# Mixing tokens batch by batch on the two row halves of TensorE

## What was changed

Each batch is mixed by itself: an even one with stationary and moving operand on partitions 0 to 63, an odd one on 64 to 127, so that a matmul has 64 rows and 64 moving columns, and there are 24 in place of 12 for a chunk. The even and the odd half of a chunk go to different banks, 256 columns of each. The tile of matrices is half as wide and needs no zeros, so GpSimd's clearing of it and the wait on that are gone. A chunk now holds two banks (three pairs of banks and a reuse of them in the order `MB`), and `LATER` says which eviction a chunk waits for. `mixed_hi` and `mixed_lo` read both banks and write the same `ha_hi` and `ha_lo` as before.

```diff
-        mix = qk_land[:, 1].rearrange("p c h u i -> p (c h u i)")[:, 0:NP * P].rearrange("p (n k) -> p n k", n=NP)
+        mix = qk_land[:, 1].rearrange("p c h u i -> p (c h u i)")[:, 0:NP * T].rearrange("p (n t) -> p n t", n=NP)
...
-        mix_hi, mix_lo = v_hi_t, v_lo_t
+        mix_hi, mix_lo = v_hi_t[:, :, 0:T], v_lo_t[:, :, 0:T]
...
-        MB = [TB[0]] + GB + [YB[1]]
+        MB = [TB, GB, TB, YB, GB, SB, GB, YB]
...
+        def mixed_rows(c):
+            return banks[:, MB[c][0]:MB[c][1] + 1, 0:NP * T].rearrange("p h (n t) -> p n h t", n=NP)
+        def by_pair(t):
+            return t.rearrange("p (n h t) -> p n h t", n=NP, h=2)
...
-                sp.wait_ge(mix_zeroed, zeroed)
...
-                    sp.dma_start(mix[h * T:h * T + T, b // 2, h * T:h * T + T], mix_w[a, :, :])\
+                    sp.dma_start(mix[h * T:h * T + T, b // 2, :], mix_w[a, :, :])\
...
-                pool.memset(mix, 0.0).then_inc(mix_zeroed, 1)
...
+            LATER = {2: 0, 4: 1, 6: 4, 7: 3}
...
-                    if c >= len(MB):
-                        pe.wait_ge(h_hi, blk * NC + (c - 3))
-                        pe.wait_ge(h_lo, blk * NC + (c - 3))
+                    if c in LATER:
+                        pe.wait_ge(h_hi, blk * NC + (LATER[c] + 1))
+                        pe.wait_ge(h_lo, blk * NC + (LATER[c] + 1))
                     for p in range(NP):
-                        w = slice(p * P, p * P + P)
-                        mm = three(banks[:, MB[c % 4], w], ha_hi[:, c, w], ha_lo[:, c, w],
-                                   mix_hi[:, p, :], mix_lo[:, p, :], True, True)
+                        for h in range(2):
+                            r, w = slice(h * T, h * T + T), slice(p * P, p * P + P)
+                            mm = three(banks[:, MB[c][h], p * T:p * T + T], ha_hi[r, c, w], ha_lo[r, c, w],
+                                       mix_hi[r, p, :], mix_lo[r, p, :], True, True)
...
                 mix_tokens(i + 1, (1, 2))
                 pe.wait_ge(y_copied, k.batch + 1)
                 mix_tokens(i + 1, (3,))
+                pe.wait_ge(h_hi, k.batch + NC + 3)
+                pe.wait_ge(h_lo, k.batch + NC + 3)
                 turn_y(k, 0)
-                mix_tokens(i + 1, (4, 5))
+                mix_tokens(i + 1, (4,))
+                pe.wait_ge(y_copied, k.batch + 2)
+                mix_tokens(i + 1, (5,))
                 turn_y(k, 1)
                 mix_tokens(i + 1, (6, 7))
...
-                    copy(ha_hi[:, c, :], banks[:, MB[c % 4], :]).then_inc(h_hi, 1)
+                    copy(by_pair(ha_hi[:, c, :]), mixed_rows(c)).then_inc(h_hi, 1)
...
-                    minus(ha_lo[:, c, :], banks[:, MB[c % 4], :], ha_hi[:, c, :]).then_inc(h_lo, 1)
+                    minus(by_pair(ha_lo[:, c, :]), mixed_rows(c), by_pair(ha_hi[:, c, :])).then_inc(h_lo, 1)
```

More of the change, by code:

```diff
@@ L257, in build @@
         ids_landed = sem("ids_landed")
-        mix_zeroed = sem("mix_zeroed")
         warm_zeroed = sem("warm_zeroed")
@@ L334, in load_tokens, with load_mix @@
                     sp.dma_start(x_nat[:, p, :], x_pairs[blk, :, p, :]).then_inc(x_landed[h], 16)
-            def load_mix(blk, zeroed):
-                sp.wait_ge(mix_zeroed, zeroed)
+            def load_mix(blk):
                 for b in range(BB):
@@ L341, in load_mix, with load_x @@
                     h = b % 2
-                    sp.dma_start(mix[h * T:h * T + T, b // 2, h * T:h * T + T], mix_w[a, :, :])\
+                    sp.dma_start(mix[h * T:h * T + T, b // 2, :], mix_w[a, :, :])\
                       .then_inc(mix_landed, 16)
-            def load_x(blk, zeroed):
+            def load_x(blk):
                 load_tokens(blk)
-                load_mix(blk, zeroed)
+                load_mix(blk)
             sp.dma_start(idm[:, :], ids_mix).then_inc(ids_landed, 16)
@@ L352, in _ @@
             sp.wait_ge(ids_landed, 16)
-            load_mix(0, 1)
+            load_mix(0)
             sp.dma_start(ida[:, :], ids_adapter).then_inc(const_landed, 16)
@@ L389, in _ @@
             sp.wait_ge(vt_done, NC)
-            load_x(1, 2)
+            load_x(1)
             fill_wo(POS_O0, range(6, NWO), 0)
@@ L435, in iteration @@
                                                  "the branch is taken only where i + 2 is a block")
-                        load_x(blk, i + 3)
+                        load_x(blk)
                     fill_wo(k.pos + POS_O, range(NWO), i + 1)
@@ L471, in softmax @@
                 pool.tensor_tensor(pr, pr, wide(row_inv[:, :], P), ALU.mult).then_inc(sm_probs, 1)
-            def zero_mix():
-                pool.memset(mix, 0.0).then_inc(mix_zeroed, 1)
             for j in range(2):
@@ L486, in _ @@
             softmax(NC - 1)
-            zero_mix()
             def iteration(i, last):
```

## The computation

```python
def _L0_cond_ref(x, condition, weights):     # x: (32, 64, 1024), weights: (16, 64, 64)
    W = weights[condition]
    return jnp.einsum('bct,bcd->bdt', x, W)
...
x = x + _L0_attn_ref(_L0_cond_ref(x, itok_B_0_15, L0_cond_weights), Wq, Wk, Wv, Wo)
x = x + _L0_ffn_ref(_L0_cond2_ref(x, L0_cond2_weight, itok_B_1_14), gate_w, gate_b, w1, b1, w2, b2)
```

## Baseline

| | |
|---|---|
| median of three runs | 2500.5 us (2498.91 to 2506.13) |
| span of the profiled execution | 2502.1 us |
| TensorE matmuls busy | 2248.4 us, 90% |
| VectorE busy | 1446.6 us, 58% |
| ScalarE busy | 1048.0 us, 42% |
| GpSimd busy | 401.8 us, 16% |
| mean granted TensorE clock | 0.946 of full speed |

### Profiler output for the unedited kernel

One profiled execution on the slowest core, in us unless ns is written; L12 is line 12 of the kernel. 1 busy time (PEld: TensorE's weight loads), 2 busy tenths in 40 slices (PEclk: granted clock), 3 DMA queues, 4 the chain that ended last, 5 costly groups with the idle time before them and its releaser, 6 DMA issues.

```text
span 2502.1 us, 35638 instructions
## 1 busy us (share of the span) xinstructions
PE 2248.4 (90%) x11394; PEld 1889.8 (76%) x11394; DVE 1446.6 (58%) x1737; ACT 1048.0 (42%) x1378; POOL 401.8 (16%) x243
## 2 busy tenths in 40 slices
PE   9998999998959999999797999999895898798968
PEld 7776877877849887777695878777785786577957
DVE  5665788764625668865352465886544357743523
ACT  3334555532523545543233254554333326631431
POOL 3451143410000023330000002443000000000000
PEclk9998999999979989999898988999997899998989
DMA  4224555422416545522231654552223257822312
GB/s 151 75 67 145 185 185 185 144 68 94 135 54 221 187 143 185 185 89 81 67 115 58 212 187 140 182 182 89 92 88 109 68 194 247 284 75 78 118 53 76
DMA packets 91473, 331.23 MB, mean 132 GB/s; under 512 B 13284, under 2 KB 13284, under 8 KB 89188
## 3 DMA queue, kind: packets, MB, share of 16 engines
q1 hardware_dynamic: 87524, 311.26, 37.4%
q0 software_dynamic: 3712, 16.78, 1.8%
HBM read 319.61 MB, written 8.39 MB: 131 GB/s over the span
## 4 chain that ended last, share of the span: by engine, by line
PE 61%; issue 12%; DVE 12%; ACT 6%; POOL 5%; DMA 3%; DVEq 0%; ACTq 0%; SPq 0%; POOLq 0%
PE banks L525 18%; PE banks L527 18%; PE banks L526 18%; DVE w_lo_t L1125 6%; POOL scratch L469 3%; DMA raw<-in_adapter_w 2%; ACT w_hi_t L863 2%; PE banks L633 2%; PE banks L634 2%; DVE row_max L1177 1%; DVE scratch L1173 1%; PE banks L651 1%; POOL scratch L471 1%; DVE row_sum L1181 1%; POOL raw L459 1%
## 5 line engine op out<-in xcount | busy, mean ns | idle before, releaser
L1125 DVE TENSOR_TENSOR w_lo_t<-raw,w_hi_t 128x1024 fp32r<-128x1024 f32 x576 | 742.1, 1310 | 92.5 <-ACT w_hi_t L863 67.1
L863 ACT ACTIVATE w_hi_t<-raw 128x1024 fp32r<-128x1024 f32 x576 | 592.5, 1053 | 388.3 <-PE banks L527 337.2
L525 PE MATMUL banks<-ha_hi,w_hi_t 128*128 128x512 f32 (+1 forms) x1536 | 588.8, 383 | 30.9 <-issue 23.4
L526 PE MATMUL banks<-ha_lo,w_hi_t 128*128 128x512 f32 (+1 forms) x1536 | 581.6, 379 | 0.0
L527 PE MATMUL banks<-ha_hi,w_lo_t 128*128 128x512 f32 (+1 forms) x1536 | 581.4, 378 | 0.0
L525 PE MATMUL banks<-yy,w_hi_t 128*128 128x512 f32 (+1 forms) x768 | 292.1, 380 | 134.8 <-issue 129.5
L525 PEld LDWEIGHTS banks<-ha_hi,w_hi_t 128*128 128x128 f32 x1536 | 292.0, 190 | 88.8 <-issue 39.5
L527 PEld LDWEIGHTS banks<-ha_hi,w_lo_t 128*128 128x128 f32 x1536 | 291.6, 190 | 49.6
L526 PEld LDWEIGHTS banks<-ha_lo,w_hi_t 128*128 128x128 f32 x1536 | 291.8, 190 | 46.9
L526 PE MATMUL banks<-yy,w_hi_t 128*128 128x512 f32 (+1 forms) x768 | 288.9, 376 | 0.0
L527 PE MATMUL banks<-yy,w_lo_t 128*128 128x512 f32 (+1 forms) x768 | 288.1, 375 | 0.0
(11 more groups left out here) (137 smaller groups left out, 2743.8 us busy)
## 6 DMA issues: line engine op xcount, KB each, us to landing
raw<-in_adapter_w SPq DMA_DIRECT2D x256, 512.0 KB, 4.4
raw<-in_w SPq DMA_DIRECT2D x192, 512.0 KB, 3.4
qk_land<-in_wq SPq DMA_DIRECT2D x32, 512.0 KB, 5.7
qk_land<-in_wk SPq DMA_DIRECT2D x32, 512.0 KB, 6.4
raw<-in_wv SPq DMA_DIRECT2D x32, 512.0 KB, 4.6
raw<-in_wo SPq DMA_DIRECT2D x32, 512.0 KB, 4.7
scratch<-in_x_pairs SPq DMA_DIRECT2D x8, 1024.0 KB, 7.1
xT<-in_x_cols POOLq DMA_DIRECT2D x8, 1024.0 KB, 6.2
```

Source lines behind the costliest of these rows:

```text
L525: pe.matmul(dst, l_hi, r_hi, start=start, stop=False)
L526: pe.matmul(dst, l_hi, r_lo, start=False, stop=False)
L863: return act.activation(dst, src, ACT.Copy)
L1125: return dve.tensor_tensor(dst, src, hi.bitcast(F32), ALU.subtract)
```

## Measured

The edit cost 1.4% of the run time.

The changed kernel takes 2538.94 us (median of four runs, 2536.78 to 2541.26) against 2500.64 us of the kernel before: a ratio of 1.0144, with a 95% interval of 1.0125 to 1.0162. The ratio is taken over all runs, which were all in the fast state, and so is not exactly the quotient of the two medians. The kernel is slower by 38 us. The profiled execution has a span of 2539.4 us against 2502.1.

The account below looks back on a forecast made before the run. TensorE was taken to set the pace where the change acts, with no gain from halves; bank waits of 5, 4 and 3 us at the three boundaries sum to 12, plus 2 for the clock: 2514 us, range 2502 to 2530.

Parts of the forecast that it names:

- the term for the clock: Whole program: 2 us added, since waits at the first boundary may bring the clock to half rate earlier.
- the third boundary at half rate and the first at full rate in its rows: Profile before: turn of 3.62 us at the third boundary against 1.95 at the first; third boundary's wait put at 3 us.
- two new waits against the smaller split of the matrices: Start of the kernel: the smaller split gains about 0.6 us, which two new waits there take back.
- no gain from the halves on TensorE's rate: Token mixing: a pair of halves takes 0.11 us like a full matmul, so twelve pairs need what twelve matmuls needed.
- The prediction's rival: Mixing: 64-column pairs start in half a score pair's time, saving 21 us, about 2492 us; faster by over 0.3%: 0.08.
- the waits for the first chunk's banks: Three boundaries: c2 waits until VectorE has emptied c0's bank pair; 3.7, about 4 and 3 us.
- The 4 us for the second boundary: Second boundary: cost taken as an estimate between those of the first and third boundaries, 4 us.
- the wait of the sixth chunk for the second adapter copy: First boundary: c5 waits for the copy, which ended at 288.18 while c5 began at 287.05; 1.1 us more.
- the 0.2 us priced in front of the first turn: First boundary: the first turn needs c2 emptied, about 0.2 us more.

## Afterwards

### Why the prediction was wrong

The prediction was right that the kernel becomes slower and gave 2514 us (2502 to 2530); 2538.94 us were measured. The step that failed is the term for the clock, priced at 2 us for the whole program and put down to the waits at the first boundary alone; that the halves could lower the clock was not in the sum. What the clock took instead is about 27 us.

**The main cause: TensorE ran at half its clock for longer.** Of the 37 us that the profiled execution is longer, 27.4 are longer busy time of TensorE and 10 are waits. The mean granted clock fell from 0.946 to 0.937, which is about 50 us more at 1.2 in place of 2.4 GHz (an estimate). The fall has two causes, and runs tell them apart:

- The mixing matmuls with 64 moving columns. At the start, where no such fall was before, the clock fell 4.3 us after the mixing began and stayed low for 17 us; 7.9 us were lost. With the bank waits at the start taken away it still fell (6.0 us lost there). With 128 columns for each half, and rows, banks and waits as in the change, it did not (0.3 us lost), and the program was 0.89% slower than the kernel before, not 1.44%.
- The gap in front of the third chunk (of the eight, of 128 features each, that a block is mixed in) at the first boundary (between blocks 0 and 1), where TensorE waits until VectorE has emptied the banks of the first chunk. With the full matmuls of before and only the new bank order and waits, the clock fell behind that gap as in the change, and the program was 0.92% slower. With the gap filled by 15 matmuls that compute nothing it was 0.56% slower, and the boundary cost 7.8 in place of 14.4 us. With the halves and the gap filled the boundary still cost 12.2 us: there either cause is enough for some 20 us at half clock.

The prediction asked how many microseconds TensorE would wait, and gave the rate behind the wait 2 us. It had the third boundary at half rate and the first at full rate in its rows, and did not price what the first would cost if it came to be like the third: that boundary alone lost about 12 us beyond its wait (14.7 us less 3.1). At the start it set two new waits against the smaller split of the matrices, net zero, and did not ask what the clock would do. The Trainium skill, "TensorE: Matmul & The Clock Gate", section "HAM oscillation — how this bites in real kernels", describes a matmul stream whose waits (there for DMAs) send it back to the lower clock, so that it pays for that on top of the wait: the trace agrees at the first boundary, 3.12 us of wait and then half clock for 27 us. The Trainium skill, "TensorE: Matmul & The Clock Gate", "Part 1: The HAM clock gate", lets the clock depend on how busy the engine has been; at the start the profile has it busy for 4.12 of 4.30 us, with one gap in it, and with that gap removed for all of 5.50 us, and the clock fell. So a busy engine in the profile was not enough here, and the measurement decides.

**Right: no gain from the halves on TensorE's rate.** The prediction took a pair of halves to need as long as a full matmul, 0.11 us, from the score matmuls. The mixing pairs start every 0.11 us at full clock and every 0.21 at half. The prediction's rival, a pair in half that time and 21 us saved, did not come: half as many moving columns bought nothing. The Trainium skill, "TensorE: Matmul & The Clock Gate", section "LDWEIGHTS (loading the stationary operand)", makes the load depend on the columns of the stationary operand and not on its rows; the stationary operand has 128 columns in both kernels, and the trace agrees: a load takes 0.19 us at full clock with 64 rows as with 128.

**Right: the waits for the first chunk's banks.** Predicted were about 3.7, 4 and 3 us at the three boundaries; measured 3.12, 3.55 and 3.31, and 0.16 at the start. All these waits make 10.1 us. The 4 us for the second boundary were a guess between the other two, so that it came near is partly luck.

**Did not come: the wait of the sixth chunk for the second adapter copy**, priced at 1.1 us at the first boundary. At half rate the fifth chunk takes longer than the copy, and no such wait stands in the trace; nor does the 0.2 us priced in front of the first turn (the first of the two small stages among the mixing). With full clock the wait for the copy is there: 0.99 us in the run with the full matmuls of before, the new waits and the gap filled.

**Still open.** About 4 us were lost between the first and the second boundary, in a stretch that the change does not touch; the five other variants that were run lose 2 to 5 us there too. What does it was not tried. Nor is it known why the first boundary still ran at half clock for some 10 us with full matmuls and the gap filled, against 3.4 in the kernel before.

### What to carry to other kernels

A wait or a thinner matmul on TensorE has two prices: its own time, and the clock that follows. Before a stretch is given waits or smaller matmuls, look at its granted clock and at what TensorE does in the microseconds before and behind it; if it is at full clock now, the change may cost several times the wait (at the first boundary here 3.1 us of wait became a loss of 14.7). Packing small matmuls into row halves is worth its banks only if the rate of a pair, read from a pair that the kernel already has, is better than that of the full matmul.

### What the runs showed of the hardware that was not expected

- A TensorE that the profile shows as busy without a gap can lose its clock: with the bank waits at the start taken away it was busy for 5.50 of 5.50 us, nearly all of it with pairs of matmuls of 64 rows and 64 moving columns, and then had 13.7 us at half clock. The same pairs with 128 columns, one every 0.11 us too, held full clock through the start.
- Matmuls with no use can pay: with full matmuls and the new waits, 15 of 512 columns, 3.67 us of work in the gap at the first boundary, took the ratio to the kernel before from 1.0092 to 1.0056 and that boundary's loss from 14.4 to 7.8 us.
